# Edge attention on a graph network: a 128x64 memset on POOL behind each gather of 128 rows

**Trace summary.** The page is one execution under the profiler, slowest core; times in us unless marked ns, Lnnn a source line. Parts: engine busy times, 40 slices in busy tenths (PEclk is TensorE's granted clock), DMA queues, the critical chain, the costliest instruction groups (busy, mean ns, idle before and its releaser), DMA issues. The chain is left out here.

```text
span 7323.1 us, 97165 instructions
## 1 busy us (share of the span) xinstructions
PE 4444.4 (61%) x25691; PEld 3273.3 (45%) x25691; DVE 3632.0 (50%) x7669; ACT 2260.3 (31%) x7764; POOL 3127.0 (43%) x3162
## 2 busy tenths in 40 slices
PE   1599577777767036655555515885265777677764
PEld 1366456556545024444433304774123555555542
DVE  8211488888843432222212211111424899999875
ACT  0132366666632110000002201221011555555550
POOL 0330477777720257777750010001103666666640
PEclk9999788888889566677765557997566888888885
DMA  3333688888841233333350026872114777777752
GB/s 118 87 124 120 201 255 256 258 253 255 256 95 56 68 89 103 103 104 104 104 100 26 26 41 203 264 250 73 57 57 150 224 224 226 228 228 222 222 154 78
DMA packets 603761, 1110.04 MB, mean 152 GB/s; under 512 B 157032, under 2 KB 416238, under 8 KB 599843
## 3 DMA queue, kind: packets, MB, share of 16 engines
q0 software_dynamic: 204144, 617.42, 29.2%
q1 hardware_dynamic: 399216, 488.05, 21.0%
HBM read 983.67 MB, written 208.59 MB: 163 GB/s over the span
## 5 line engine op out<-in xcount | busy, mean ns | idle before, releaser
L714 POOL DMA_INDIRECT l3e_kv<-t_table,k_recs x912 | 989.7, 1085 | 482.8 <-issue 245.6
L1370 PE MATMUL l2e_pA<-l2e_row,l2e_oh 128*128 128x257 f32 x1824 | 698.6, 549 | 740.6 <-issue 473.7
L714 POOL DMA_INDIRECT l0e_kv<-t_table,k_recs x912 | 973.8, 1068 | 296.2 <-issue 260.0
L1324 POOL DMA_INDIRECT l2e_row<-t_table,l2e_idx x912 | 883.9, 969 | 278.7 <-issue 277.7
L1370 PEld LDWEIGHTS l2e_pA<-l2e_row,l2e_oh 128*128 128x128 f32 x1824 | 475.1, 273 | 963.8 <-issue 871.9
L991 ACT ACTIVATE l0e_vw<-l0e_kv,l0e_w 128x64 f32<-128x64 f32 x2736 | 679.9, 334 | 0.0
L991 ACT ACTIVATE l3e_vw<-l3e_kv,l3e_w 128x64 f32<-128x64 f32 x2736 | 679.7, 334 | 0.1
L900 PE MATMUL l3e_pQE<-l3e_qb,l3e_ohT 128*128 128x256 bf16 x2736 | 413.5, 311 | 389.5 <-issue 359.4
L1349 DVE SCALAR_TENSOR_TENSOR l2e_acc<-l2e_acc,k_itf,l2e_pA 128x257 f32<-128x257 f32 x228 | 110.0, 482 | 933.3 <-issue 878.6
L948 PE MATMUL l0e_pA<-l0e_vw,l0e_ohf 128*128 128x260 f32 x1824 | 544.0, 450 | 10.9 <-ACT l0e_vw L991 7.3
L900 PEld LDWEIGHTS l3e_pQE<-l3e_qb,l3e_ohT 128*128 128x128 bf16 x2736 | 291.7, 110 | 485.9 <-issue 410.4
(11 more groups left out here) (452 smaller groups left out, 7439.9 us busy)
## 6 DMA issues: line engine op xcount, KB each, us to landing
exp_w<-in_L_gnn_w SPq DMA_DIRECT2D x224, 512.0 KB
t_table<-l0n_tab SPq DMA_DIRECT2D x26, 2048.0 KB, 6.8
l0e_qb<-t_q SPq DMA_DIRECT2D x228, 192.0 KB, 6.1
l3e_qb<-t_q SPq DMA_DIRECT2D x228, 192.0 KB, 4.1
t_agg<-l0e_acc SPq DMA_DIRECT2D x228, 130.0 KB
t_agg<-l3e_acc SPq DMA_DIRECT2D x228, 130.0 KB
l0e_drow<-t_drow SPq DMA_DIRECT2D x57, 512.0 KB, 6.6
l3e_drow<-t_drow SPq DMA_DIRECT2D x57, 512.0 KB, 6.2
```

The source lines that it names most:

```text
L714: pool.indirect_dma_start(kv[:, n % SK, g, :], None, table[:, :], bass.IndirectOffsetOnAxis(ap=K["recs"][:, n, g, ridx:ridx + 1], axis=0)) ...
L1324: pool.indirect_dma_start(row[:, s, g, 0:D], None, table[:, :], bass.IndirectOffsetOnAxis(ap=idx[:, i, g:g + 1], axis=0)).then_inc(row_rea ...
L1370: last = pe.matmul(pA[s % 2][:, 0:W], oh[:, s, g, :], row[:, s, g, :], start=(g == 0), stop=(g == G - 1))
```

**Starting point.**

| | before |
|---|---|
| median of three runs | 7315.62 us (7307.28 to 7315.75) |
| profiled execution | 7325.13 us, span 7323.1 us |
| busy: PE, DVE, ACT, POOL | 61%, 50%, 31%, 43% of the span |
| layer-0 gathers, first to last start | 795.9 to 2064.0 us |
| layer-3 gathers, first to last start | 5597.4 to 7068.1 us |

**Reference program.**

```python
src, dst = edge_index[0], edge_index[1]
rel = rel_w[edge_relations]
mod_k = K[src] + 0.2 * rel[:, None, :]
scores = jnp.einsum('ehd,ehd->eh', Q[dst], mod_k) / D ** 0.5
seg_max = jax.ops.segment_max(scores, dst, num_segments=N)
ex = jnp.exp(scores - seg_max[dst])
denom = jax.ops.segment_sum(ex, dst, num_segments=N)
w = ex / denom[dst]
agg = jax.ops.segment_sum(w[:, :, None] * V[src], dst, num_segments=N)
```

**Patch.** POOL sets a 128x64 bf16 tile to zero behind each gather, 912 times in each of the two stages. The tile has two halves that alternate from item to item, and a semaphore counts the memsets, on which POOL waits once an item for those of the item two before. Nothing reads the tile.

```diff
         acc = S.sb("acc", [P, BI, H, HV])
+        rest = S.sb("rest", [P, 2, G, 64], BF16)
+        rested = S.sem("rested")
         pQE = [S.ps(f"pQE{j}", [P, G, D]) for j in range(2)]
...
                 if n >= SK:
                     pool.wait_ge(vwa_ready, n - SK + 1)
                     pool.wait_ge(vwd_ready, n - SK + 1)
+                if n >= 2:
+                    pool.wait_ge(rested, G * (n - 1))
                 for g in range(G):
                     pool.indirect_dma_start(kv[:, n % SK, g, :], None, table[:, :],
                                             bass.IndirectOffsetOnAxis(ap=K["recs"][:, n, g, ridx:ridx + 1], axis=0)).then_inc(kv_ready[n % SK], 16)
+                    pool.memset(rest[:, n % 2, g, :], 0.0).then_inc(rested, 1)
```

**Outcome.** About level: a run takes 0.30% more time than it did.

The kernel with the memsets takes 7334.57 us (median of 15 runs, 7321.8 to 7354.17) against 7315.75 us (median of 15, 7306.87 to 7323.77): a ratio of 1.0030, 95% interval 1.0022 to 1.0038. It is slower by some 19 us, well short of the forecast 105 us. The profiled execution has a span of 7335.0 us.

The account below looks back on a forecast made before the run. The prediction took POOL to pace layer 0, with slack for it in layer 3. It added 100 us for layer 0 and 5 us for layer 3 to 7315.6 us, giving about 7420 us, range 7325 to 7530 us.

Parts of the forecast that it names:

- That POOL sets the pace in layer 0, and has no slack there: Layer-0 edge attention: POOL's 912 gathers are busy 973.8 us, idle 296.2 us, of which 260.0 us is issue.
- That each memset adds 0.11 us to POOL's sequence, 100 us in layer 0: Layer-0 stage: each memset counted at 0.11 us on POOL, on the path, 912 x 0.11 = 100 us.
- The strongest way to the other side: Gap before each gather: memset runs inside the idle 0.30 us, costs nothing, 7316 us; within 0.2% given 0.16.
- The opposite error: Gap before each gather: memset splits it, each part pays its own start, another 0.1 us per gather, some 7520 us.
- That layer 3 loses little: Layer-3 stage: POOL waits 208.3 us for ScalarE, VectorE is busy 457.5 of 500 us; 5 us counted.
- That the long gathers are VectorE in the way, not slack: Layer-0 gathers of 2 to 3 us, about one in four items: VectorE blocks them, not full DMA queues.

**Why the prediction was too high.**

The kernel became slower by 19 us (7334.57 against 7315.75 us), where 105 us had been forecast. The time lies at the low end of the stated range of 7325 to 7530 us, but not for the reasons that were added up for it. The direction and the place were right, the size was not: the main cause of the small cost is that the memset runs almost wholly inside the 0.30 us that POOL leaves idle between two gathers anyway: of its 0.17 us only 0.03 us lengthens the step from gather to gather.

- **That POOL sets the pace in layer 0, and has no slack there: right.** The argument was that its idle time there is nearly all issue. A memset of 240 columns behind each gather took 0.31 us, made the sequence of layer-0 gathers 146.2 us longer, and the kernel 7485.13 us. The lengthened step, 1.25 to 1.43 us, gives 156 us for 912 gathers, so nearly all of it reached the stage's length, and little is swallowed by transfers or by VectorE.
- **That each memset adds 0.11 us to POOL's sequence, 100 us in layer 0: wrong, and this is the term that failed.** The forecast took 0.11 us from the length and the spacing of two back-to-back memsets and added it to a step of 0.95 + 0.30 us. The price alone wasn't far off: those two memsets wrote one partition (1x64), but a second 128x64 memset behind the first did cost 0.09 us (with two behind each gather the kernel took 7445.93 us). What failed is adding it on top: the 0.30 us isn't a piece that must follow whatever came last. Behind a 0.166 us memset the next gather started after 0.155 us, so memset and idle time together fill 0.32 us where 0.30 us had been idle; with gathers that are longer by 6 ns (median 949 to 955 ns) the median step went from 1.254 to 1.280 us. 912 x 0.026 us is 24 us, in place of the 100 us. The profiled executions show 12.8 us more in layer 0; in them what the long gathers and the waits for buffers take beyond the ordinary steps was smaller by some 11 us, for which no run shows a cause. With memsets of one column, the step unchanged, the layer-0 gathers took 8.8 us less than before in the profiled execution, so such a difference between two single executions says little, and the medians, with 19 us in all, are to be believed.
- **What the step is made of** came out of three lengths. With one column (0.12 us) the idle time behind the memset was 0.19 us and the kernel took 7316.86 us, the time of before (ratio 1.0003, interval 0.9991 to 1.0016). With 64 columns (0.17 us) it was 0.16 us, with 240 columns (0.31 us) again 0.16 us. An ordinary gather starts at the later of two moments: 0.30 us behind the last gather, or 0.16 us behind the last memset. By these two figures an estimated 0.14 us of memset is free and all beyond is paid; no length between 0.12 and 0.17 us was run. The exception is the memsets that VectorE holds (last section).
- **The strongest way to the other side was that the memset runs inside the gap and costs nothing.** This mechanism was the true one; the time that it led to, within 0.2% of before, had been given 16 in 100. Only the remainder that sticks out, 0.03 us, kept the time off 7316 us. What should have raised its chance: the gap was a constant 0.30 us even where the releaser named was another engine, and the back-to-back memsets before the first gather overlapped with no gap at all. Such a gap belongs to the gather, and isn't a toll on every instruction. The opposite error, that the gap is split in two and each part costs a start in full, is excluded by the same idle times: the memset starts at once behind the gather. (It had been put at some 7520 us; 0.1 us for each of the 912 gathers of layer 0 gives 7511 us.)
- **That layer 3 loses little: right** (5 us forecast, 6.7 us in the profiled executions, which is within their noise: with memsets of one column it was 4.7 us). With the 240-column memsets in layer 3 alone the kernel took 7340.94 us (ratio 1.0031, interval 1.0014 to 1.0048): POOL's waits for free buffers fell by 154 us, from 237.2 to 83.0 us, and the stage grew by 18.9 us.
- **That the long gathers are VectorE in the way, not slack: borne out by the traces of before and after** (last section). No run took the VectorE operation away, but the traces have a contrast: in layer 0 all 55 gathers that start inside a one-hot comparison are held, and of the 192 that start inside a product of 1.22 us, with one input in PSUM, none is longer than 0.97 us.

The Trainium skill, page "GPSIMD Engine Reference", section "3.1 Elementwise — side-by-side cycle accounting", names a cost of dispatch for each instruction on this engine, made of two software steps, and gives about 156 ns for VectorE's. The 0.155 us behind a memset is of that size, which alone shows nothing: the 0.30 us behind a gather is not, and back-to-back memsets pay neither (a second one cost 0.09 us). Here only the measured gaps tell what overlaps. Which part of the chip spends the 0.30 us no run shows.

**What to carry to other kernels.**

An idle gap of constant length before an instruction can be free room for small work of another kind on that engine: before one adds it to the sum as if it came on top, price the new instruction as the excess over the gap, and give "it fits inside" a chance of its own. Near such a limit cost is not proportional: here 0.12 us of work was free, 0.17 us cost 0.03 us, and a second memset of the same size cost three times what the first did. The same lengthening of one engine's sequence, by memsets of 240 columns, is worth nearly its full length in the stage that this engine paces (146.2 us) and about an eighth of that in the stage where it waits for others (18.9 us).

**What the runs showed of the hardware.**

The gather that is long once in four items is held by one VectorE operation, the comparison that builds the one-hots. The timeline of the kernel before, VectorE and then POOL:

```profile
1303.77 2.28 DVE L737 TENSOR_TENSOR l0e_oh<-k_iotab,k_dlb 128x2048 bf16<-128x2048 bf16 x1
1305.97 0.19 DVE L816 COPY l0e_vw<-l0e_w 128x16 f32<-128x16 f32 x1
```

```profile
1302.88 0.95 POOL L714 DMA_INDIRECT l0e_kv<-t_table,k_recs  x1 [0.30 <-issue]
1304.14 2.77 POOL L714 DMA_INDIRECT l0e_kv<-t_table,k_recs  x1 [0.30 <-issue]
1307.21 0.95 POOL L714 DMA_INDIRECT l0e_kv<-t_table,k_recs  x1 [0.30 <-issue]
```

The comparison runs from 1303.77 to 1306.05 us; the gather that starts inside it ends at 1306.91, 0.86 us after its end. Between 1200 and 1700 us there are 23 such operations, each with one gather that starts inside it; these 23 are 1.98 to 2.98 us long, and all end 0.82 to 0.86 us behind the operation. No other gather there is longer than 1.5 us. With the memsets the same window has 22 of both, ending 0.83 to 0.86 us behind. A gather that starts before the operation is not held: after the change one starts at 1305.83 and takes 0.95 us, though the operation starts at 1305.91, and the operation takes its ordinary 2.28 us too. Shorter holds come from other VectorE operations: of the 69 gathers of layer 0 that before the change start inside the 0.42 us operation of L825, whose two inputs lie in SBUF, 47 are held, and end 0.82 us behind it.

After the change, VectorE and then POOL:

```profile
1305.91 2.28 DVE L742 TENSOR_TENSOR l0e_oh<-k_iotab,k_dlb 128x2048 bf16<-128x2048 bf16 x1
```

```profile
1305.83 0.95 POOL L718 DMA_INDIRECT l0e_kv<-t_table,k_recs  x1 [0.16 <-POOL l0e_rest L720]
1306.79 0.17 POOL L720 MEMSET l0e_rest<- 128x64 bf16 x1
1307.11 1.91 POOL L718 DMA_INDIRECT l0e_kv<-t_table,k_recs  x1 [0.16 <-issue]
```

The memset at 1306.79 lies wholly inside the VectorE operation (1305.91 to 1308.19) and takes its ordinary 0.17 us, while the gather behind it is held until 1309.02. The Trainium skill, page "SBUF — State Buffer", section "SBUF: two separate sides", says that a VectorE operation with two inputs in SBUF excludes only GpSimd work that reads SBUF, and that whichever of the two starts first holds the other off for its whole length. The comparison has two such inputs, the memset reads none and the gather reads its row numbers there, so the trace agrees as to which of the two is held. With the gather first it does not agree, and the measurement decides: before the change 98 of these comparisons start while a gather runs, and none takes more than 2.32 us, against a usual 2.28 us.

Memsets are held too, by another VectorE operation: the comparisons that build the turned one-hots (L751 and L754), with one tensor input, 0.75 us for 2048 columns where the one with two inputs takes 2.28 us. A memset that starts inside one of them ends 0.08 to 0.09 us behind it. In layer 3 after the change:

```profile
6018.01 0.74 DVE L751 TENSOR_SCALAR l3e_ohT<-l3e_drow,k_pidx 128x2048 bf16<-128x2048 bf16 x1
6018.67 0.74 DVE L754 TENSOR_SCALAR l3e_ohrT<-l3e_erow,k_pidx 64x2048 bf16<-64x2048 bf16 x1
```

```profile
6018.87 0.63 POOL L720 MEMSET l3e_rest<- 128x64 bf16 x1
6019.19 1.80 POOL L718 DMA_INDIRECT l3e_kv<-t_table,k_recs  x1
```

So 11 memsets of layer 0 and 56 of layer 3 take 0.6 to 0.7 us in place of 0.17 us, which is why the mean (173 and 196 ns) is above the median of 166 ns. The next gather doesn't wait for their end: it starts 0.32 us behind their start, as behind any other of these memsets.
